# A selective scan on one core: contraction, direct term, turned rows and projection of a tile moved to other steps

**Profiler page.** How to read it: one execution, slowest core, us unless ns; L and a number is a source line. 1 busy time by engine, 2 the same in 40 slices (tenths; PEclk the granted TensorE clock), 3 DMA queues, 4 the chain that set the end, 5 groups by cost and what they waited for, 6 DMA issues and landing times. The chain is left out here.

```text
span 2012.4 us, 33078 instructions
## 1 busy us (share of the span) xinstructions
PE 1685.2 (84%) x10712; PEld 997.6 (50%) x10712; DVE 1428.4 (71%) x2937; ACT 1093.4 (54%) x1773; POOL 774.7 (38%) x500
## 2 busy tenths in 40 slices
PE   4789999999899995888888988888889847777776
PEld 2444444544444442555555555555555536566552
DVE  2666676667666662878887688887877837877867
ACT  2333433334333333867777677876777725555533
POOL 1000100000000002868777677886867633343300
PEclk9899999999999997867777677886776868998988
DMA  4223233322332225545554355554454341221002
GB/s 133 94 97 128 101 118 117 109 99 99 120 120 105 94 89 126 142 119 132 131 132 131 102 135 146 136 137 127 127 136 113 83 123 43 63 61 44 22 1 84
DMA packets 257299, 212.11 MB, mean 105 GB/s; under 512 B 21440, under 2 KB 243648, under 8 KB 257184
## 3 DMA queue, kind: packets, MB, share of 16 engines
q1 hardware_dynamic: 257184, 210.69, 36.2%
HBM read 126.72 MB, written 83.89 MB: 105 GB/s over the span
## 5 line engine op out<-in xcount | busy, mean ns | idle before, releaser
L942 POOL TENSOR_TENSOR s_z<-s_a,s_dtb 128x1024 f32<-128x1024 f32 x256 | 595.8, 2364 | 8.9 <-DMA s_dtb<-dt 8.9
L967 PE MATMUL s_U<-s_dtx,s_bd 32*128 32x256 f32 x2048 | 363.7, 483 | 116.3 <-DVE s_h L1129 48.1
L1114 DVE TENSOR_TENSOR s_a<-s_h,s_dA 128x512 f32<-128x512 f32 x512 | 326.8, 678 | 41.6 <-ACT s_dA L1054 41.6
L967 PEld LDWEIGHTS s_U<-s_dtx,s_bd 32*128 32x128 f32 x2048 | 218.4, 227 | 243.0 <-issue 89.5
L1054 ACT ACTIVATE s_dA<-s_z 128x512 f32<-128x512 f32 x512 | 287.3, 593 | 90.3 <-DVE s_a L1114 84.0
L1129 DVE TENSOR_TENSOR s_h<-s_a,s_U 128x512 f32<-128x512 f32 x460 | 293.4, 678 | 2.5 <-PE s_U L967 2.3
L1046 ACT ACTIVATE s_z<-s_z 128x1024 f32<-128x1024 f32 x256 | 267.2, 1044 | 5.7 <-POOL s_z L942 5.7
L307 POOL TENSOR_SCALAR m_pt<-m_mv 128x4 f32<-128x4 f32 x16 | 3.7, 231 | 597.5 <-DVE m_mv L638 597.5
L513 ACT ACTIVATE m_sl<-m_gu 128x512 f32<-128x512 f32 x144 | 85.4, 593 | 202.2 <-PE m_gu L327 202.0
L326 PE MATMUL m_gu<-m_xnT,m_gate_w 128*128 128x512 f32 x288 | 155.8, 623 | 46.5 <-DVE m_hb L616 40.1
L1011 PE MATMUL s_Y<-s_h,s_cd 128*32 128x256 f32 x2048 | 183.7, 521 | 1.9 <-DVE s_h L1129 1.9
(11 more groups left out here) (188 smaller groups left out, 2546.7 us busy)
## 6 DMA issues: line engine op xcount, KB each, us to landing
bcd<-m_bcd SPq DMA_DIRECT2D x32, 1024.0 KB, 4.0
s_dtb<-dt SPq DMA_DIRECT2D x256, 128.0 KB, 2.9
s_dtx<-dtx SPq DMA_DIRECT2D x128, 128.0 KB, 3.0
s_bd<-bcd SPq DMA_DIRECT2D x128, 128.0 KB, 3.1
s_cd<-bcd SPq DMA_DIRECT2D x256, 64.0 KB, 2.8
xc<-m_xc SPq DMA_DIRECT2D x16, 512.0 KB, 2.7
G<-m_G SPq DMA_DIRECT2D x16, 512.0 KB, 2.9
dt<-m_dt SPq DMA_DIRECT2D x16, 512.0 KB, 3.0
```

Of the source, the lines that this page charges most:

```text
L942: pool.tensor_tensor(z[:, t % ZR].rearrange("p (n d) -> p n d", n=4), a16[:], dtb[:, j % RING, t % 4].unsqueeze(1).broadcast_to([P, 4, DI] ...
L967: mm = pe.matmul(U[:, t % 2, n // 2, n % 2 * DI:(n % 2 + 1) * DI], bd[r, s, q, n % 2 * P:(n % 2 + 1) * P], dtx[r, s, q], start=True, stop= ...
L1114: v.tensor_tensor(a[:, at], h[:, (t - 1) % HR, at], dA[:, at], ALU.mult).then_inc(v_ok.sem, 1)
```

**Starting point.**

| | before |
|---|---|
| time, median of 3 | 2015.1 us |
| profiled execution: its time / its span | 2014.17 / 2012.4 us |
| mean granted TensorE clock, whole span | 0.857 |
| PE busy | 1685.2 us (84%) |
| DVE busy | 1428.4 us (71%) |
| ACT busy | 1093.4 us (54%) |
| POOL busy | 774.7 us (38%) |

**Task.**

```python
def step(h, inp):
    dA_t, dB_t, x_t, C_t, t = inp
    h = h * dA_t + dB_t * x_t[:, :, None]
    nrm = jnp.sqrt(jnp.sum(h * h, axis=(1, 2), keepdims=True))
    fac = jnp.minimum(20.0 / (nrm + 1e-08), 1.0)
    h = jnp.where(t % 10 == 0, h * fac, h)
    y = jnp.einsum('bdn,bn->bd', h, C_t) + D_param * x_t
    return (h, y)
...
x_out = x_ssm * (gate * jax.nn.sigmoid(gate)) @ W_out.T
```

**Patch.** TensorE issues `contract` of a tile not at its last step but at the first step of the next tile, behind the norm if there is one; `direct` and the `turn` of the tile before go to the third step, behind the norm; `project` goes to the second step of the tile after. On ScalarE `projected` goes to the third step and `turned` to the fourth, behind the tanh. On VectorE `gated` goes from the second step, between `decayed` and `driven`, to the end of the third. The counts of N's order follow. No instruction is added or dropped.

```diff
--- before.py
+++ after.py
@@ -875,13 +875,13 @@
             return min(t // STEPS + 1, NC)
 
         def norm_at(t):
-            return t // STEPS + max(t - 2, 0) // 4 + max(t - 3, 0) // 4
+            return t // STEPS + max(t - 3, 0) // 4 + max(t - 6, 0) // 4
 
         def turn_at(j):
-            return 2 * j + norms_until(4 * j + 5)
+            return 2 * j + norms_until(4 * j + 6)
 
         def project_at(j):
-            return 2 * j + 1 + norms_until(4 * j + 6)
+            return 2 * j + 1 + norms_until(4 * j + 9)
 
         block = ctx.enter_context(nc.Block())
 
@@ -1021,14 +1021,17 @@
                     drive(t + 2)
                 if t % STEPS == 0:
                     norm(t)
-                if t % 4 == 1:
-                    if j:
-                        turn(j - 1)
+                if t == 0:
+                    direct(0)
+                if t % 4 == 0 and j:
+                    contract(j - 1)
+                if t % 4 == 1 and j > 1:
+                    project(j - 2)
+                if t % 4 == 2 and j:
                     direct(j)
-                if t % 4 == 2 and j:
-                    project(j - 1)
-                if t % 4 == 3:
-                    contract(j)
+                    turn(j - 1)
+            contract(NTILE - 1)
+            project(NTILE - 2)
             turn(NTILE - 1)
             project(NTILE - 1)
 
@@ -1086,16 +1089,17 @@
                 if t + 1 < L:
                     decay_exp(t + 1, 0)
                     decay_exp(t + 1, 1)
-                if t % 4 == 2 and j:
-                    turned(j - 1)
-                if t % 4 == 3 and j:
-                    projected(j - 1)
+                if t % 4 == 2 and j > 1:
+                    projected(j - 2)
                 if t % STEPS == 0:
                     norm(t)
                 if t + 2 < L:
                     decay_tanh(t + 2)
                 if t % STEPS == 0:
                     scale_c(t)
+                if t % 4 == 3 and j:
+                    turned(j - 1)
+            projected(NTILE - 2)
             turned(NTILE - 1)
             projected(NTILE - 1)
 
@@ -1141,10 +1145,10 @@
             for t in range(L):
                 decayed(t, 0)
                 decayed(t, 1)
-                if t % 4 == 1 and t > 4:
-                    gated(t // 4 - 1)
                 driven(t, 0)
                 driven(t, 1)
+                if t % 4 == 2 and t > 4:
+                    gated(t // 4 - 1)
             gated(NTILE - 1)
```

**Effect.** The edit saved 3.2% of the run time.

The changed kernel takes 1942.9 us (median of 4 runs, 1938.7 to 1954.3), the kernel before 2013.6 us in the same comparison. The ratio is 0.968, with a 95% interval of 0.964 to 0.973: faster by 3.2%.

What follows compares the result with a forecast made beforehand. In the scan neither VectorE nor TensorE is full; they hold each other up once a tile. Half of 114 us of waits (41 decay, 73 contraction), 57 us, was to go, giving 1958 us, range 1925 to 1990.

Steps and rivals of the forecast that it cites:

- the two waits at the end of a tile: VectorE's waits in the scan for the late decay and for the contraction: 41 and 73 us, 114 us in all.
- the half: Share of VectorE's 114 us of decay and contraction waits in the scan counted as gain: 57 us.
- The wait that was to stay at the gate: At low clock drive and contraction outlast the two steps of 2.56 us hiding them; about 1 us a tile stays.
- ScalarE's wait for the projection: ScalarE waits 2.01 us at a tile's end, costing VectorE 1.05 us; the change takes it off the step's front.
- The norms: Norms at steps 4j+2 find TensorE late, those at multiples of four find it free; taken as even.
- The limit by TensorE: TensorE must still do 351 us of every 400, so at most 100 us of the scan's 816 can go.
- The way to the other side: TensorE's backlog delays drives and 4j+2 norms, clock falls; 26 norms and 64 tiles lose; about 2025 us; slower 0.07.

**Why the prediction was right, and in which terms it was not.**

**The main cause of the gain is the place of the gate in VectorE's list.** VectorE carries the state from step to step and executes its list in order, so a gate that waits for TensorE's contraction holds up the next state update. Before, the gate stood only 1.3 us ahead of where it does little harm: with VectorE's gate moved behind the two additions of its step, and nothing else changed, the kernel took 1944.0 us (ratio 0.968, 0.962 to 0.973), the same ratio as with the whole change (1942.9 us, 0.968, 0.964 to 0.973). VectorE's wait ahead of the gate fell from 79.9 to 14.1 us in the changed kernel's scan and to 16.0 us with the one move. TensorE's clock has a smaller part: with the one move, at most 48.6 us of the 63.9 us by which the wait fell can come of the place by itself (38 waits, each shorter by up to 1.28 us), and the rest goes with contractions that ran faster (147.1 us in all, where it was 183.7); in the changed kernel they did not (188.9 us). Whether the clock rose because of the move isn't shown.

**Which wait would go.** The forecast was 1958 us (1925 to 1990), and 1942.9 us was measured. The prediction took the two waits at the end of a tile, for the contraction (73 us over the scan) and for the decay behind the projection (41 us), and counted half of their sum, 57 us. The scan became 67.8 us shorter, and the medians differ by 70.7 us. The mechanism held for the contraction; the half did not hold for either wait. The gate's wait fell by 65.8 us of 79.9, 82%; the decay's, inside the scan, by 5.7 us of 33.4, 17%. Two misses of opposite sign made a sum that is near, and that is luck: the half was not worked out from the steps ahead of it.

**The wait that was to stay at the gate.** The prediction left about 1 us a tile, for tiles at low clock; if all 64 tiles were such, 64 of the 73 us would have stayed, and most of the forecast gain would have had to come from the decay. What is left is 14.1 us in 16 waits, 0.9 us each: the size of a single wait was right, but it arises in 16 tiles of 64. The trace of the kernel before could have told this, as only 38 of its 64 gates waited at all, 2.1 us each, and in its stretch at a clock of 0.90 neither of two did.

**ScalarE's wait for the projection.** The prediction said that this wait is taken off the front of ScalarE's step. That step was wrong. The copy of the projection was still ahead of the tanh (the first half of making the decay), only in the tile's third step in place of the fourth, and TensorE comes to the projection later, behind contraction and drive: ScalarE's idle time ahead of the copy rose from 56.6 to 103.5 us. Most of it falls where VectorE does not need ScalarE, as ScalarE's idle time for VectorE's multiplication fell from 84.0 to 6.2 us; so little was lost, but little was won either. With that copy put behind the tanh in the changed kernel, ScalarE's wait went in part to the turned rows (24.2 us, where it was 2.3): VectorE's wait for the decay was 33.4 us, where it was 35.3 (both with the 8 us ahead of the scan), and the profiled scan 3.1 us shorter. The Trainium skill states, on its page "TensorE: Matmul & The Clock Gate" under "Step-by-step: what each phase is for", that TensorE alone reorders, and only its weight loads. ScalarE's rows agree: with its copy waiting 2.21 us, until 1004.41 in the changed kernel's trace, the tanh behind it, which needs nothing of that copy, started at 1004.68.

**The norms.** They were taken as even, one kind late and the other early. The wait for the norm's sum rose from 35.2 to 42.5 us. That is 7.3 us of loss, about a tenth of the gain.

**The limit by TensorE.** The prediction bounded the gain at 100 us by TensorE's 351 busy us of 400 at the clock of then. The gain stayed inside. The bound itself is soft, since TensorE's busy time in the scan fell from 713 to 658 us with the same matmuls, while its clock rose from 0.76 to 0.82. Of this figure the Trainium skill says, on "Perfetto Trace Analysis" under "Identifying the Most-Contended Engine", that matmul busy time is a poor measure of the room left on TensorE; the trace agrees, as the share of the whole run is 84% before and after, at 2012.4 and 1952.5 us.

**The way to the other side.** It was that TensorE's later work costs more than the contraction's slack gives, to 2025 us, and that the clock falls as the waits go. In the change as a whole this did not come, and the clock in the scan rose, from 0.76 to 0.82. But the first mechanism is there: with contraction and gate where they were before, and direct term, turned rows and projection on their new steps, the kernel took 2069.0 us (ratio 1.031, 1.024 to 1.038), since these pieces then start the contraction later and the gate waits 121.3 us. The change as a whole hides this behind the later gate. And with the contraction alone put back to the tile's last step the gate waited 2.1 us, but VectorE waited 40.7 us for the drive (1955.3 us; the interval overlaps the changed kernel's). So of the parts, the gate's move is shown to be enough for the gain; the others are shown to move waits among gate, drive and decay, and in the changed kernel no gain over the gate's move alone is shown for them. Only with the copy of the projection put behind the tanh as well was the kernel faster than with the gate's move alone: 1930.6 against 1944.0 us, all four executions below all four on the same chip.

What stays open: why the one move of the gate lowered the decay's wait as well (41.6 to 26.0 us). In its trace ScalarE's idle time ahead of the projection's copy fell from 56.6 to 35.1 us, so the projections came less late, but what brought that about, the move or the clock, wasn't isolated. Nor was the changed kernel run with the gate alone put back.

**What to carry to other kernels.**

When the engine that carries a recurrence waits for a side result, look first at where that engine's own list consumes it: a move past one or two of its instructions adds no work, and here it brought as much as the change that also reordered the producers. Count such a wait by how many tiles have it and how long each is, not by its worst tile; and when several pieces move together, test the smallest one alone, since others in the same change can cost as much as it brings. And when a piece that waits is moved to another step to free the work behind it, check that in its new place it really stands behind that work: here the copy of the projection changed its step and still stood ahead of a tanh.

**What the runs showed of the hardware.**

TensorE's granted clock goes back and forth between its two levels within a tile of 10 to 13 us in this scan, though in the kernel before matmuls fill 87% of it (713 of 818 us). Three drives of eight matmuls in that kernel, the first and the second in one tile:

```profile
...
1009.95 1.13 PE L967 MATMUL s_U<-s_dtx,s_bd 32*128 32x256 f32 x8 [0.68 <-DVE s_h L1129]
...
1016.03 2.08 PE L967 MATMUL s_U<-s_dtx,s_bd 32*128 32x256 f32 x8
...
1023.42 1.13 PE L967 MATMUL s_U<-s_dtx,s_bd 32*128 32x256 f32 x8 [0.60 <-DVE s_h L1129]
...
```

The granted clock is 1.00 in the first and the third, and 0.50 in the second. The same contraction of 32 matmuls takes 1.93 us at the full level and 3.64 us at the half. The Trainium skill says on "TensorE: Matmul & The Clock Gate", under "HAM oscillation — how this bites in real kernels", that waits for DMA between bursts of matmuls can make the clock go back and forth so; this case agrees in so far as the kernel whose gate waits most (121.3 us) had the lowest clock in the scan, 0.70, but the order among the others does not follow their waits (0.77 with 2.1 us, 0.82 with 14.1 us). What decides the clock in the faster kernels isn't settled here.
